# A decoder block on one core: order of the work at the seam between linear attention and cross attention

## What was changed

In the vector engine's program the norm of the last linear attention batches is split into two functions, the root (`root`) and the scaling (`scale_x1`), and at the seam other work stands between the two. The four score tiles of pair 0 for the maxima are made between the products of the first values, in banks 2, 3, 6 and 0 (`first_max_scores`, `first_maxima`) instead of 4 to 7. The centring of the output weight follows them and the last norm. GpSimd's split of that weight is made in two halves, after its work for pairs 1 and 4 of batch 0, and the projection waits for the half that it reads. ScalarE's order among values, square, root and row copy follows suit. The store of the last two x1 batches is renamed and the residual load no longer waits for `qm_ps`.

```diff
--- before.py
+++ after.py
@@ -373,12 +373,11 @@
         sp.wait_ge(stored, 16)
         sp.dma_start(c["raw"][:, 0], batch_cols(x1_dram, 0)).then_inc(raw_in, 16)
 
-        def store_last():
-            for b in (B - 2, B - 1):
-                sp.wait_ge(x1_out, b + 1)
-                sp.dma_start(batch_cols(x1_dram, b), x1[:]).then_inc(stored, 16)
-
-        la.store_last = store_last
+        def store_x1(b):
+            sp.wait_ge(x1_out, b + 1)
+            sp.dma_start(batch_cols(x1_dram, b), x1[:]).then_inc(stored, 16)
+
+        la.store_x1 = store_x1
 
     @block.gpsimd
     def _(pool):
@@ -553,7 +552,7 @@
                               dmask[:].rearrange("p (o n) -> p o n", o=1).to_broadcast([P, NT, P]),
                               ALU.mult).then_inc(s_out, 1)
 
-        def normalise(b):
+        def root(b):
             dve.wait_ge(est_out, 3 * b + 3)
             if not (isinstance(b, int) and b == 0):
                 dve.wait_ge(x1_out, b)
@@ -562,6 +561,8 @@
             dve.wait_ge(rs_out, 2 * b + 1)
             dve.scalar_tensor_tensor(out=rs[:], in0=rs[:], scalar=-3.0, in1=est[:], op0=ALU.add,
                                      op1=ALU.mult).then_inc(rs_out, 1)
+
+        def scale_x1(b):
             dve.wait_ge(rs_out, 2 * b + 2)
             if not (isinstance(b, int) and b == 0):
                 dve.wait_ge(stored, 16 * b)
@@ -624,7 +625,8 @@
             if b in (2, 3):
                 low_rank(b - 2)
             if not last:
-                normalise(b - 1)
+                root(b - 1)
+                scale_x1(b - 1)
             if b in (3, 4):
                 compare_in(b - 3)
             if b in (5, 6):
@@ -642,14 +644,11 @@
         dve.tensor_reduce(psc[:], wabs[:].rearrange("p k (j n) -> p n (k j)", n=D), AX.X, ALU.add).then_inc(f_sum, 1)
         for b in range(1, B):
             step(b, b % 2, b == B - 1)
-        la.normalise = normalise
+        la.root, la.scale_x1 = root, scale_x1
         la.finish_y_last = lambda: finish_y(B - 1, 1)
 
-        def deviate_last():
-            subtract_mean(B - 1)
-            sum_squares(B - 1)
-
-        la.deviate_last = deviate_last
+        la.subtract_mean_last = lambda: subtract_mean(B - 1)
+        la.sum_squares_last = lambda: sum_squares(B - 1)
 
     @block.tensor
     def _(pe):
@@ -836,6 +835,7 @@
     SCORE = (ps[:, 0:2, :], ps[:, 2:4, :])
     SMAX = (ps[:, 4:6, :], ps[:, 6:8, :])
     FIRST_KEY, FIRST_QUERY = (ps[:, 2, :], ps[:, 3, :]), (ps[:, 6, :], ps[:, 0, :])
+    FIRST_SMAX = (FIRST_KEY, FIRST_QUERY)
     PV, ROW, KEY, QUERY, DEN = ps[:, 0, :], ps[:, 1, :], ps[:, 2, :], ps[:, 6, :], ps[:, 5, :]
     FIRST_VAL, VAL = (ps[:, 4, :], ps[:, 5, :]), (ps[:, 4, :], ps[:, 7, :])
     OUT = (ps[:, 4, :], ps[:, 7, :])
@@ -872,8 +872,8 @@
 
         sp.wait_ge(la.f_step, 3 * DK + DK)
         load_masks(0)
-        la.store_last()
-        sp.wait_ge(la.qm_ps, 2 * B)
+        la.store_x1(B - 2)
+        la.store_x1(B - 1)
         load_residual(0)
         sp.wait_ge(la.stored, 16 * B)
         next_load(1)
@@ -926,12 +926,12 @@
             pool.wait_ge(c_rounded, b + 1)
             pool.tensor_tensor(c_lo[:], raw_c, f32(c_hi[:]), ALU.subtract).then_inc(c_split, 1)
 
-        def split_output_weight():
+        def split_output_weight(half):
+            rows = slice(half * HALF, half * HALF + HALF)
             pool.wait_ge(wo_centred, 2)
-            pool.wait_ge(la.y_out, 2 * B)
-            pool.tensor_copy(wo_hi[:], wo[:]).then_inc(wo_split, 1)
-            pool.wait_ge(wo_split, 1)
-            pool.tensor_tensor(wo_lo[:], wo[:], f32(wo_hi[:]), ALU.subtract).then_inc(wo_split, 1)
+            pool.tensor_copy(wo_hi[:, rows], wo[:, rows]).then_inc(wo_split, 1)
+            pool.wait_ge(wo_split, 2 * half + 1)
+            pool.tensor_tensor(wo_lo[:, rows], wo[:, rows], f32(wo_hi[:, rows]), ALU.subtract).then_inc(wo_split, 1)
 
         def batch(b, first, last):
             for p in range(PAIRS):
@@ -943,6 +943,8 @@
                 add_key_tiles(g, 3, False)
                 high_sums(g, first and p == 0)
                 low_sums(g)
+                if first and p in (1, HALF):
+                    split_output_weight(p // HALF)
                 if p == PAIRS - 3 and not last:
                     split_c(b + 1)
                 if last and p == PAIRS - 2:
@@ -957,7 +959,6 @@
         split_c(0)
         pool.tensor_copy(x_hi[:], raw_x).then_inc(x_rounded, 1)
         split_x(0)
-        split_output_weight()
         batch(0, True, False)
         with pool.Fori(1, B - 1) as b:
             batch(b, False, False)
@@ -1070,12 +1071,13 @@
             keys_hi(g, g, FIRST_KEY[g])
         for g in range(2):
             queries_hi(g, g, FIRST_QUERY[g])
-        values_out(0, (0, 1, 2), FIRST_VAL)
+        values_out(0, (0, 1), FIRST_VAL)
         la.square_last()
-        values_out(0, (3, 4, 5), FIRST_VAL)
+        values_out(0, (2, 3, 4), FIRST_VAL)
         la.deviation_last()
-        values_out(0, (6, 7), FIRST_VAL)
+        values_out(0, (5, 6), FIRST_VAL)
         shift_row(0)
+        values_out(0, (7,), FIRST_VAL)
         batch(0, True, False)
         with act.Fori(1, B - 1) as b:
             batch(b, False, False)
@@ -1117,6 +1119,12 @@
                 for h in range(2):
                     dve.tensor_tensor_reduce(junk[:, t % 2, h], SMAX[t % 2][:, h], mask[:], -1.0, -LOWEST, ALU.add,
                                              ALU.min, nmx[:, t, h * DH:h * DH + 1]).then_inc(nm_out, 1)
+
+        def first_maxima(t):
+            dve.wait_ge(smax_ps, t + 1)
+            for h in range(2):
+                dve.tensor_tensor_reduce(junk[:, t % 2, h], FIRST_SMAX[t % 2][h], mask[:], -1.0, -LOWEST, ALU.add,
+                                         ALU.min, nmx[:, t, h * DH:h * DH + 1]).then_inc(nm_out, 1)
 
         def reciprocal(g):
             dve.wait_ge(recip0_out, g + 1)
@@ -1195,22 +1203,28 @@
         for g in range(2):
             keys_lo(g, g, FIRST_KEY[g])
         la.finish_y_last()
-        la.normalise(B - 2)
+        la.root(B - 2)
         for g in range(2):
             queries_lo(g, g, FIRST_QUERY[g])
+        la.scale_x1(B - 2)
         prepare_mask(0, True)
         prepare_mask_columns(0, True)
-        la.deviate_last()
+        dve.wait_ge(bo_ps, 1)
+        dve.tensor_tensor(bo[:], c["bo"][:], ps[:, 1, 0:1].to_broadcast([P, DK]), ALU.subtract).then_inc(bo_centred, 1)
+        la.subtract_mean_last()
+        dve.wait_ge(mask_done, 1)
+        dve.wait_ge(consts, 3)
+        first_maxima(0)
+        la.sum_squares_last()
+        for t in range(1, NT):
+            first_maxima(t)
+        la.root(B - 1)
+        la.scale_x1(B - 1)
         dve.tensor_reduce(wo_sum[:], wo[:], AX.X, ALU.add).then_inc(wo_centred, 1)
-        la.normalise(B - 1)
         dve.wait_ge(wo_centred, 1)
         dve.scalar_tensor_tensor(out=wo[:], in0=wo_sum[:].rearrange("p (k o) -> p k o", o=1).to_broadcast([P, PAIRS, D]),
                                  scalar=-1.0 / D, in1=wo[:], op0=ALU.mult, op1=ALU.add).then_inc(wo_centred, 1)
-        dve.wait_ge(bo_ps, 1)
-        dve.tensor_tensor(bo[:], c["bo"][:], ps[:, 1, 0:1].to_broadcast([P, DK]), ALU.subtract).then_inc(bo_centred, 1)
         dve.wait_ge(bo_centred, 1)
-        dve.wait_ge(consts, 3)
-        negated_maxima(0, 0, 0)
         batch(0, True, False)
         dve.reg_mov(tiles_scored, NT * (per_pair(1, 0) + 1) + 1)
         with dve.Fori(1, B - 1) as b:
@@ -1255,6 +1269,12 @@
                 mm = pe.matmul(banks[:, h], ones_r[OWN[h], :], shift[OWN[h], :], start=False, stop=True)
             mm.then_inc(st_ps, 1)
 
+        def first_max_scores(t):
+            toks = slice(t * P, (t + 1) * P)
+            for h in range(2):
+                mm = pe.matmul(FIRST_SMAX[t % 2][h], q_hi[OWN[h], 0, toks], k_hi[OWN[h], 0], start=True, stop=True)
+            mm.then_inc(smax_ps, 1)
+
         def max_scores(g, p, t):
             par, toks = p % 2, slice(t * P, (t + 1) * P)
             for h in range(2):
@@ -1297,7 +1317,7 @@
 
         def project(b, half, first):
             if first:
-                pe.wait_ge(wo_split, 2)
+                pe.wait_ge(wo_split, 2 * half + 2)
             pe.wait_ge(att_out, PAIRS * b + HALF * half + HALF - 1)
             for m in range(DK):
                 cols = slice(m * P, (m + 1) * P)
@@ -1370,7 +1390,7 @@
                     keys(b2, g + 2, p2)
                     queries(b2, g + 2, p2)
                 if p == 0 and not first:
-                    project(b - 1, 1, False)
+                    project(b - 1, 1, True)
                 if p == HALF:
                     project(b, 0, first)
                 if p == PAIRS - 1 and not last:
@@ -1388,24 +1408,28 @@
         for m in range(DK):
             mm = pe.matmul(ps[:, 1, 0:1], c["mean_w"][:], c["bo"][:, m:m + 1], start=(m == 0), stop=(m == DK - 1))
         mm.then_inc(bo_ps, 1)
+        pe.wait_ge(k_lo_out, 2)
+        pe.wait_ge(q_hi_out, 1)
```

(26 more changed lines are left out.)

## The program it belongs to

```python
def linear_attention(x, W_q, W_k, W_v, W_g, W_o, mask):    # chunks of 32 tokens
    S = einsum('bncd,bnkd->bnck', (x @ W_q.T), (x @ W_k.T)) * mask
    O = einsum('bnck,bnkd->bncd', S, x @ W_v.T)
    return sigmoid(x @ W_g.T) * O @ W_o.T + x

def cross_attention(q_in, k_in, v_in, key_mask, ...):
    qw = (q_in @ Wq + bq).reshape(B, M, 16, 64)
    kw = (k_in @ Wk + bk).reshape(B, N, 16, 64)
    vw = (v_in @ Wv + bv).reshape(B, N, 16, 64)
    a = einsum('bmhd,bnhd->bhmn', qw, kw) / sqrt(64.0)
    a = softmax(where(key_mask, a, -inf), axis=-1)
    return einsum('bhmn,bnhd->bmhd', a, vw).reshape(B, M, 1024) @ Wo + bo

x = layernorm(x + linear_attention(x, ...))
x = layernorm(x + cross_attention(x, ctx, ctx, key_mask, ...))
x = layernorm(x + feed_forward(x, ...))
```

## Baseline

| | |
|---|---|
| time, median of 3 runs | 1358.77 us (1357.2 to 1359.16) |
| profiled execution, its own time | 1358.39 us |
| its span in the profile | 1356.5 us |
| TensorE (PE) busy | 1302.3 us, 96% |
| VectorE (DVE) busy | 923.3 us, 68% |
| ScalarE (ACT) busy | 829.8 us, 61% |
| GpSimd (POOL) busy | 773.2 us, 57% |
| TensorE's share of the chain that ended last | 91% |

### Profiler output for the unedited kernel

One profiled execution on the slowest core, in us unless ns is written; L12 is line 12 of the kernel. 1 busy time (PEld: TensorE's weight loads), 2 busy tenths in 40 slices (PEclk: granted clock), 3 DMA queues, 4 the chain that ended last, 5 costly groups with the idle time before them and its releaser, 6 DMA issues.

```text
span 1356.5 us, 20922 instructions
## 1 busy us (share of the span) xinstructions
PE 1302.3 (96%) x7056; PEld 881.1 (65%) x7056; DVE 923.3 (68%) x1803; ACT 829.8 (61%) x1122; POOL 773.2 (57%) x447
## 2 busy tenths in 40 slices
PE   6999979999999999999999999999999998899995
PEld 4777756657566656666666666657666665577773
DVE  5678776674766676576657656674775678678885
ACT  2354436674766566565757665675666666678983
POOL 3504327885877687667958767694876787300000
PEclk9999989999999999999999999999999999899997
DMA  6311220000100100010010001000100100111100
GB/s 210 108 39 57 80 79 1 1 1 1 65 1 1 64 0 0 0 64 0 0 64 0 0 0 64 0 0 18 46 0 0 63 1 1 40 38 47 46 32 31
DMA packets 25535, 42.85 MB, mean 32 GB/s; under 512 B 3440, under 2 KB 7936, under 8 KB 25488
## 3 DMA queue, kind: packets, MB, share of 16 engines
q1 hardware_dynamic: 24672, 39.10, 8.5%
q0 software_dynamic: 816, 3.15, 0.7%
HBM read 29.66 MB, written 12.58 MB: 31 GB/s over the span
## 4 chain that ended last, share of the span: by engine, by line
PE 91%; DVE 3%; ACT 2%; POOL 2%; issue 1%; DMA 0%; POOLq 0%; SPq 0%; ACTq 0%; DVEq 0%
PE ps L1276 16%; PE ps L1253 14%; PE ps L48 11%; PE ps L50 10%; PE ps L49 10%; PE ps L1255 4%; PE ps L1261 4%; PE ps L1267 3%; PE ps L1309 2%; PE ps L1310 2%; PE ps L1308 2%; PE ps L1625 2%; PE ps L1624 2%; PE ps L1285 2%; PE ps L57 2%; PE ps L721 1%
## 5 line engine op out<-in xcount | busy, mean ns | idle before, releaser
L1118 DVE CUSTOM_DVE_ANT_0 junk<-ps,mask 128x512 bf16<-128x512 f32 x512 | 319.9, 687 | 94.2 <-PE ps L1261 92.8
L977 ACT ACTIVATE prob<-ps,mcol 128x1024 f32<-128x1024 f32 x256 | 281.8, 1116 | 138.2 <-PE ps L1255 134.9
L905 POOL TENSOR_TENSOR acc<-acc,prob 128x1024 f32<-128x1024 f32 x128 | 306.9, 2398 | 11.5
L902 POOL TENSOR_TENSOR acc<-prob 128x1024 f32<-128x1024 f32 x64 | 154.0, 2406 | 227.4 <-ACT prob L977 226.4
L1276 PE MATMUL ps<-prob,v_b 128*64 128x512 f32 x1024 | 244.5, 599 | 0.0
L919 POOL TENSOR_TENSOR acc_lo<-acc,acc_hi 128x1024 f16<-128x1024 f32 x64 | 138.8, 2169 | 5.1
L1276 PEld LDWEIGHTS ps<-prob,v_b 128*64 128x64 f32 x1024 | 67.8, 136 | 107.8 <-issue 73.9
L1253 PE MATMUL ps<-q_hi,k_hi 64*128 64x512 f32 x512 | 115.6, 446 | 4.6 <-DVE rs L226 2.8
L1261 PE MATMUL ps<-k_hi,q_hi 64*128 64x512 f32 x512 | 103.0, 398 | 6.4 <-DVE nmx L1118 5.5
L1255 PE MATMUL ps<-shift,ones_r 64*128 64x512 f32 x512 | 102.7, 395 | 0.0
L1253 PE MATMUL ps<-q_hi,k_lo 64*128 64x512 f32 x512 | 102.6, 395 | 0.0
(11 more groups left out here) (213 smaller groups left out, 2983.0 us busy)
## 6 DMA issues: line engine op xcount, KB each, us to landing
x_in<-in_xT SPq DMA_DIRECT2D x8, 512.0 KB, 3.7
x_scratch<-x_a SPq DMA_DIRECT2D x8, 512.0 KB, 2.9
raw<-in_cT SPq DMA_DIRECT2D x8, 512.0 KB, 5.7
raw<-x_scratch SPq DMA_DIRECT2D x8, 512.0 KB, 4.9
y<-x_scratch SPq DMA_DIRECT2D x8, 512.0 KB, 3.8
y_scratch<-y SPq DMA_DIRECT2D x8, 512.0 KB, 2.8
y_c<-y_scratch SPq DMA_DIRECT2D x8, 512.0 KB, 4.1
outT<-x SPq DMA_DIRECT2D x8, 512.0 KB, 2.8
```

The costliest lines, as they stand in the source:

```text
L902: pool.tensor_tensor(total, prob[:, 0], prob[:, 1], ALU.add).then_inc(acc_out, 1)
L905: pool.tensor_tensor(total, total, prob[:, kt], ALU.add).then_inc(acc_out, 1)
L977: act.activation(prob[:, i].rearrange("p h t -> p (h t)"), SCORE[i % 2].rearrange("p h t -> p (h t)"), ACT.Exp, scale=SCALE, bias=mcol[:, ...
L1118: dve.tensor_tensor_reduce(junk[:, t % 2, h], SMAX[t % 2][:, h], mask[:], -1.0, -LOWEST, ALU.add, ALU.min, nmx[:, t, h * DH:h * DH + 1]).t ...
```

## Timing with the edit

The edit hardly moved the run time (-0.49%).

The changed kernel took 1351.44 us (median of 6 runs, 1349.3 to 1353.53) beside 1357.7 us for the kernel before (median of 6 runs, 1356.68 to 1359.16): a ratio of 0.9951, 95% interval 0.9939 to 0.9964, or 6.3 us less, which is small but clear of the noise. Its profiled execution took 1352.18 us, with a span of 1350.4 us.

What follows compares the result with a forecast made beforehand. TensorE was taken as the limit (96% busy), carrying any delay before the first pair to the end. 9 us gained minus 3 of stall, plus 0 to 2 of clock and rounding, gave 7 to 8 less: 1351.2 us, range 1348.0 to 1355.5.

Steps and rivals of the forecast that it cites:

- TensorE carries a delay at the seam to the end: Most of the run: TensorE is the limit (96% busy), so a delay ahead of the first attention pair lasts to the end.
- Key scores 9 us earlier, near 194: Pair 0 on TensorE: with maxima between value products, key scores start 9 us earlier than 203.31; preceding work ends near 194.
- A stall of about 3 us in pair 0: TensorE needs pair 1's maxima near 197; VectorE has norm and weight passes to 199, so TensorE stalls about 3 us.
- A kept clock returns 0 to 2 us: Pair 0 took 13.94 us against pair 1's 12.34, with slow first products; a kept clock would return up to 2 us.
- The sum: 7 to 8 us less: Whole kernel: 9 minus 3, plus 0 to 2 of clock and a little rounding, giving 1351.2 us.
- GpSimd's split in pairs 1 and 4 costs nothing on the path: Two pieces of about 3.2 us make GpSimd 2 us late; its sums are awaited a pair later, so nothing is counted.
- The strongest way to the other side: Stall drops clock for a whole pair, GpSimd's late pieces hold up TensorE's sums: about 1359 us; chances 0.08 same, 0.03 slower.

## Afterwards

### Why the prediction was right

The main cause of the measured 6.3 us is that the eight maxima of pair 0 no longer queue on VectorE behind the last norm and the weight, but run between the value products, where VectorE was waiting. From the bias product (the last one that both kernels make in the same place) to the first key scores TensorE took 203.31 - 178.14 = 25.17 us before and 194.89 - 178.56 = 16.33 us after: 8.84 us gained. Pair 0 then lasts 16.41 us instead of 13.94: 2.47 us given back. The difference is 6.37 us, and the time fell by 6.3. Most of the 8.84 us are waits of TensorE that are gone: 6.85 us for these maxima, which VectorE reached only at 196.32 though their first scores were made at 192.28, and 1.62 us for ScalarE. Moving the weight's centring and its split alone, with the maxima left where they were, gave 1.9 us (ratio 0.9985, 0.9975 to 0.9994); the whole change, but with VectorE's two passes over the weight ahead of six of the eight maxima, gave 9.2 us (1348.64 beside 1357.84 us). So it is the interleaving, and the place that this change gives the weight costs time. The smaller pieces of the change (ScalarE's order, the bias centred earlier, the renamed store, the residual load that no longer waits) were not run alone; in the changed kernel the only wait of TensorE that the profile shows from the seam to 300 us, 2.68 us, is for VectorE's maxima of pair 1.

- **TensorE carries a delay at the seam to the end.** Right. It has hardly any idle time behind the seam in both kernels (busy 691.74 and 691.78 of the 692 us from 308 to 1000), and the 6.37 us found at the start of pair 1 are the 6.3 us found in the time.
- **Key scores 9 us earlier, near 194.** Right: 8.84 us relative to the bias product, at 194.89 (8.42 us earlier on the clock of the traces, as the changed kernel's seam began 0.42 us later).
- **A stall of about 3 us in pair 0, since VectorE has the norm and 4.6 us of weight passes, to 199, before the maxima of pair 1.** Right: VectorE reached them at 199.83, and TensorE's wait showed as 2.68 us of idle, ended at 201.19 by the first two of these maxima. TensorE was to need them near 197 and stood still from about 198.5, so both ends came about a microsecond late and the length held. With the two passes moved behind these maxima pair 0 took 11.89 us; with the stall filled by repeated products it took 14.94 us, which puts the wait at 3.05 us at most (2.88 us by the start of the tile behind it).
- **A kept clock returns 0 to 2 us.** This term came out near its lower end. Before, the products behind the long gap ran at the lower level (granted clock 0.50, 1.2 GHz, from 203.3 to 207.7). After, the long gap is gone, but the new stall, 2.68 us of idle, brought the lower level back: 0.50 again from 202.2 to 203.3, and 0.63 us for a product that took 0.40 just ahead of it. Pair 0 ran 1.47 us longer for it, against about 13.94 - 11.89 = 2.05 us before, so only 0.6 us came back. With it the measured terms are 8.84 - 3.05 + 0.58 = 6.37 us. The Trainium skill, "TensorE: Matmul & The Clock Gate", section "What's actually happening", says that the throttled state is the default and that activity releases it; the run with the stall filled agrees, as its clock stayed at 1.00 through the same stretch.
- **The sum: 7 to 8 us less.** Too high, though its terms held. Nine us earlier, 3 us of stall and 0 to 2 us of clock add up to 6 to 8 us; the step from there to 7 to 8, called rounding, had no source, and 6.3 us were measured. That the time was met so closely (1351.44 us measured, 1351.2 forecast) is partly luck: the forecast started from 1358.77 us for the kernel before, and the six runs beside the changed kernel put it at 1357.7 us.
- **GpSimd's split in pairs 1 and 4 costs nothing on the path.** Right: a piece took 1.04 + 2.40 us (about 3.2 us forecast), GpSimd ran 2 us late after pair 1, with the adds of pair 2 at once behind it (229.25), had caught up at 251.91, and pair 1 lasted 12.35 us beside 12.34 before.
- **The strongest way to the other side, a gain eaten by clock and GpSimd.** It didn't happen: the clock fell again, but took only 1.47 us of the 8.84, and GpSimd took nothing.

### What to carry to other kernels

When work of a shared engine is moved behind a critical piece, ask at once when that engine is next wanted: here the order "maxima, norm, weight, next maxima" only moved 4.6 us of a side job from in front of one consumer to in front of the next, and 4.5 us of the gain stayed there (3.05 of wait and 1.47 of clock). A side job without a near deadline belongs into the engine's gaps, or behind the last thing that the limiting engine waits for; both places were faster than the one chosen, by 2.8 and 3.8 us (1348.64 and 1347.62 beside 1351.44 us). With the passes in the gap the single runs overlap with those of the changed kernel (1347.66 to 1350.26 beside 1349.3 to 1353.53 us), but the traces agree: from the bias product to the start of pair 1 it took 3.47 us less. With the passes behind the maxima of pair 1 it took 3.75 us less to the start of pair 2. A short idle time of TensorE is to be priced with the slow products behind it: here half as much again.

### What the runs showed of the hardware

VectorE's second pass over the weight, which reads two tensors, the weight and its sums, took 2.29 us in the changed kernel and 4.38 us when it stood behind the maxima of pair 1, beside GpSimd's sums over the exponentials. In that run GpSimd's add had started first, at 202.18, and took its usual 2.39 us; the pass started at 202.34, and when the add was done at 204.57 it had another 2.15 us to go. A GpSimd product of 128x16 elements, which took 0.22 us elsewhere, started at 204.65 and took 2.15 us, to just behind the end of the pass at 206.72. The first pass (one tensor input) took 2.28 us beside GpSimd as it does alone. In the changed kernel the second pass had started first, at 197.62, and it was GpSimd's first sum that paid: 3.64 us beside this pass against 2.39 us.

```profile
198.49 3.64 POOL L902 TENSOR_TENSOR acc<-prob 128x1024 f32<-128x1024 f32 x1 [27.39 <-ACT prob L978]
```

The Trainium skill, "GPSIMD Engine Reference", section "1. Specifications", names a contention of the two engines' SBUF interfaces where a VectorE instruction has two SBUF inputs. The two passes agree: the one with two inputs was slowed or slowed GpSimd, the one with one input did neither. Which engine pays wasn't the same in the two kernels, and in each of these overlaps it was the one that started second: it was late by about what the other still had to do, and the other kept its length. The run with the stall filled shows it once more (the pass from 194.47 took 2.29 us, the sum that started at 195.32 took 3.70 us). No run here changed the order of the starts alone.
